# A branch hint at the head of every turn of a graph kernel's loops

## The diff under test

A helper makes the loop of one engine with the option hint_back_edge set. [...] The ten loops of the attention and the layers whose number of turns is fixed use the helper: three of each of TensorE, VectorE and ScalarE, and one of SyncE, which issues DMA transfers. The loops over leftover edges stay as they were. Nothing else changes.

```diff
+        def loop(eng, begin, end):
+
+            return nc.Fori(begin, end, engines=bass.OrderedEngineSet([eng.engine]), hint_back_edge=True)
+
...
-                with sp.Fori(2, BUCKETS - 1) as i:
+                with loop(sp, 2, BUCKETS - 1) as i:
...
-            with act.Fori(1, LEFT_AT) as b:
+            with loop(act, 1, LEFT_AT) as b:
...
-            with act.Fori(LEFT_AT, BLOCKS - 1) as b:
+            with loop(act, LEFT_AT, BLOCKS - 1) as b:
...
-                with act.Fori(2, BUCKETS - 1) as i:
+                with loop(act, 2, BUCKETS - 1) as i:
...
-            with vec.Fori(1, LEFT_AT) as b:
+            with loop(vec, 1, LEFT_AT) as b:
...
-            with vec.Fori(LEFT_AT, BLOCKS - 1) as b:
+            with loop(vec, LEFT_AT, BLOCKS - 1) as b:
...
-                with vec.Fori(2, BUCKETS - 1) as i:
+                with loop(vec, 2, BUCKETS - 1) as i:
...
-            with pe.Fori(1, LEFT_AT) as b:
+            with loop(pe, 1, LEFT_AT) as b:
...
-            with pe.Fori(LEFT_AT, BLOCKS - 1) as b:
+            with loop(pe, LEFT_AT, BLOCKS - 1) as b:
...
-                with pe.Fori(2, BUCKETS - 1) as i:
+                with loop(pe, 2, BUCKETS - 1) as i:
```

## What the kernel has to compute

```python
N, E, D, L = 6250, 200000, 128, 3
h = relu(layernorm(x))
# attention: edges come sorted by dst
hw = h @ W
score = hw[src] @ a[:D] + hw[dst] @ a[D:]
e = exp(-leaky_relu(score, 0.2)) * edge_weight
h_prime = segment_sum(e[:, None] * hw[dst], src) / segment_sum(e, src)
x = x + elu(h_prime)
# three layers over the same edges
h = relu(layernorm(x))
for i in range(L):
    msg = relu(h[src] + edge_attr)
    g = h + segment_sum(msg, dst)
    g = relu(bn(g @ W1[i] + b1[i])) @ W2[i] + b2[i]
    h = bn(g)
    if i != L - 1:
        h = relu(h)
out = x + h
```

## The kernel as it stood

| what | before |
| --- | --- |
| time, median of 3 runs | 6068.2 us |
| profiled execution: its own time, its span | 6064.3 us, 6062.6 us |
| instructions in the profile | 143637 |
| busy: TensorE, VectorE, ScalarE, GpSimd | 4352.5, 4006.5, 2712.0, 3196.2 us |
| instruction queues: q8, q14 | 80 packets, 1.31 MB; 73 packets, 0.60 MB |
| chain that ended last, by engine | PE 65%, issue 24%, DVE 5% |

### Its profile

How to read it: one execution, slowest core, us unless ns; L and a number is a source line. 1 busy time by engine, 2 the same in 40 slices (tenths; PEclk the granted TensorE clock), 3 DMA queues, 4 the chain that set the end, 5 groups by cost and what they waited for, 6 DMA issues and landing times.

```text
span 6062.6 us, 143637 instructions
## 1 busy us (share of the span) xinstructions
PE 4352.5 (72%) x50439; PEld 4180.4 (69%) x50440; DVE 4006.5 (66%) x7711; ACT 2712.0 (45%) x6908; POOL 3196.2 (53%) x2584
## 2 busy tenths in 40 slices
PE   3566645301011179999987999997999997999998
PEld 2555545300000079999987999996999996999997
DVE  7788853200000057777777888887888887888887
ACT  4899973100000057777774333334333334333334
POOL 0388880577777700000005777773666763666663
PEclk7777767655555589999998999998999999999999
DMA  9855564332222234555546888885888885888885
GB/s 132 286 194 195 173 208 139 121 109 95 97 96 103 90 117 153 152 152 153 153 126 224 267 268 269 269 267 161 273 272 270 266 270 174 265 269 269 269 277 166
DMA packets 664981, 1183.55 MB, mean 195 GB/s; under 512 B 152090, under 2 KB 489836, under 8 KB 664828
## 3 DMA queue, kind: packets, MB, share of 16 engines
q1 hardware_dynamic: 440796, 833.33, 43.5%
q10 hardware_dynamic: 142848, 181.89, 10.1%
q0 software_dynamic: 81184, 166.43, 8.2%
HBM read 966.87 MB, written 214.44 MB: 195 GB/s over the span
## 4 chain that ended last, share of the span: by engine, by line
PE 65%; issue 24%; DVE 5%; SPq 1%; DVEq 1%; ACT 1%; DMA 1%; ACTq 1%; another core or an unknown queue 0%; POOL 0%; POOLq 0%; PEld 0%; PEldq 0%
PE ps L1721 20%; PE ps L1707 14%; PE ps L1636 10%; PE ps L1623 8%; PE ps L1731 5%; PE ps L1585 2%; PE ps L1586 2%; PE ps L1575 2%; PE ps L1773 1%; DVE sums L1416 0%; DVEq L1421 0%; DVE dst_hot L1408 0%; DVE bn L1518 0%; ACTq L824 0%
## 5 line engine op out<-in xcount | busy, mean ns | idle before, releaser
L729 POOL DMA_INDIRECT unit_x<-gin_rows,unit_src x1449 | 1767.9, 1220 | 806.2 <-PE ps L1721 471.1
L682 POOL DMA_INDIRECT attr_by_slot<-abuf,ridx x1080 | 1369.3, 1268 | 543.9 <-issue 334.2
L1721 PE MATMUL ps<-dst_hot,sums 128*128 128x128 f32 x10584 | 1523.6, 284 | 151.0 <-DVE agg L1423 102.9
L938 ACT ACTIVATE sums<-sums 128x512 f32<-128x512 f32 x1512 | 836.4, 572 | 1372.1 <-issue 820.6
L1721 PEld LDWEIGHTS ps<-dst_hot,sums 128*128 128x128 f32 x10584 | 1309.0, 193 | 173.0 <-DVE agg L1423 99.2
L1707 PE MATMUL ps<-x_parts,src_turned 128*128 128x128 bf16 x15876 | 1148.9, 220 | 49.2 <-POOL x_parts L716 31.9
L1416 DVE TENSOR_TENSOR sums<-ps,sums 128x512 f32<-128x512 f32 x1512 | 909.5, 618 | 306.9 <-PE ps L1707 250.3
L1707 PEld LDWEIGHTS ps<-x_parts,src_turned 128*128 128x128 bf16 x15876 | 1028.4, 99 | 72.0 <-issue 55.8
L1623 PE MATMUL ps<-h_win,turned_hot 128*128 128x130 bf16 x7791 | 628.2, 223 | 541.3 <-issue 511.6
L1636 PE MATMUL ps<-val,src_hot 128*128 128x129 f32 x5194 | 729.1, 287 | 286.6 <-issue 285.1
L1250 DVE TENSOR_REDUCE z<-ps 128x6 f32<-128x24 f32 (+1 forms) x490 | 83.6, 179 | 1256.3 <-remote 984.7
(11 more groups left out here) (242 smaller groups left out, 4805.9 us busy)
## 6 DMA issues: line engine op xcount, KB each, us to landing
sums<-attr_by_slot SPq DMA_DIRECT2D x756, 448.0 KB
src_turned<-rows_by_group SPq DMA_DIRECT2D x756, 224.0 KB
turned_hot<-rows_by_block ACTq DMA_DIRECT2D x392, 384.0 KB
attr_by_slot<-zeros SPq DMA_DIRECT2D x36, 3136.0 KB, 26.4
unit_attr<-in_edge_attr SPq DMA_DIRECT2D x204, 448.0 KB
abuf<-in_edge_attr SPq DMA_DIRECT2D x72, 960.0 KB
unit_x<-gin_rows,unit_src POOLq DMA_INDIRECT x1449
attr_by_slot<-abuf,ridx POOLq DMA_INDIRECT x1080
```

The costliest lines, as they stand in the source:

```text
L682: pool.indirect_dma_start(out=attr_table, out_offset=bass.IndirectOffsetOnAxis(ap=ridx[:, g, t0 + t:t0 + t + 1], axis=0), in_=abuf[:, k % ...
L729: pool.indirect_dma_start(out=unit_x[:, half_place(k), t, :], out_offset=None, in_=gin_rows[n], in_offset=bass.IndirectOffsetOnAxis(ap=uni ...
L938: act.activation(attr[:, first:first + tiles, :], attr[:, first:first + tiles, :], ACT.Relu).then_inc(s_msg, 1)
L1721: ins = pe.matmul(ps[:, 7, 0:WINDOW], attr[:, b, :], dst_hot[:, HOT[c], b % G_TILES, :], start=(b == 0), stop=(b == BLOCKS - 1))
```

## Forecast, written ahead of the run

TensorE was taken to bound attention and layers; some half of 15 us of added register instructions on VectorE in the layers would arrive, so 6068 + 7 gives about 6075 us, range 6020 to 6098 us.

## On the chip

Run time stayed within half a per cent, up by 0.34%.

The changed kernel takes 6086.4 us (median of 9 runs, 6078.8 to 6101.2) where the one before, run beside it, takes 6068.4 us (10 runs): ratio 1.0034, 95% interval 1.0023 to 1.0044, or 14 to 27 us slower. The ratio answers to 20 us; the two medians differ by 18.0 us.

What follows compares the result with a forecast made beforehand.

Steps and rivals of the forecast that it cites:

- the likeliest band: Whole kernel: a time within 0.2% of the one before, given chance 0.41, against 0.24 faster and 0.35 slower.
- a price of each turn: All changed loops: the hint adds a few register instructions per turn and engine; in the layers 0.15 us a turn.
- nothing to win at the branch: TensorE's branch back in the layers: last matmuls begin at 4066.45 us, the next turn's first at 4067.17, without a gap.
- the rival's 6000 us: Layers: VectorE's late start behind its branch is part of the 1.75 us wait; 0.7 us saved in 99 turns; no separate chance.
- Register instructions of 0.15 us per turn, half of 15 us arrives.: Layers, VectorE ahead of the window addition TensorE awaits: 99 turns of 0.15 us are 15 us, some half reaching the end.
- the 7 us that the prediction ended with: Whole kernel: net loss expected from VectorE's share in the layers, added to 6068 us.
- In the attention TensorE's queue covers it.: Attention: the added register instructions are hidden by TensorE's queue, as TensorE is busy for all of 250.00 us.

## Looking back

### Why the prediction was right in its direction and wrong in its reason

The forecast was 6075 us with a range of 6020 to 6098 us; the kernel took 6086.4 us, 20 us or 0.34% more than before. The range held the time, but the likeliest band, within 0.2%, did not. That the forecast pointed the right way is in large part luck: it rests on a price of each turn, while the time shown in the traces is lost at exits of loops, which the prediction did not consider.

**Main cause.** About half of the loss is paid at two places: where TensorE leaves its loop in the first and in the third layer. There it stands still for 3.5 and 4.1 us between two matmuls of one group, because the next block of code is only then fetched (its packet comes 6.5 and 5.2 us after the exit, where it used to come in the loop's first turn), and the group behind the loop takes 27.1 and 27.7 us instead of 21.8. That is 11.2 us. Three kernels that keep the hints elsewhere and change only this loop take the stalls away and get 10 of the 20 us back: without the hint in it the ratio to the kernel before was 1.0018, with its first instruction moved to the start of a block of code 1.0017, with a hint that says "not taken" in the last turn 1.0018, against 1.0034 with all hints (measured apart from them, each beside the kernel before). The hint in that loop alone brings both stalls, and 1.0031.

**What the hint acts on.** There was nothing to win at the branch, as the prediction read from its rows: no TensorE packet of code arrives from 3300 to 4080 us of a layer's loop in either kernel, turns of the attention are as long as before (23.2 us), and the rival's 6000 us, a gain of 0.7 us in each turn, had nothing to stand on. The step that failed is that it looked for an effect at the branch back alone; that was the author's assumption, and no run shows it. In these runs the hint also changes when code is fetched. Without it, the block behind the loop was brought in during the first turn, 7.5 us ahead of the first branch back; with it, that fetch is left out until the loop is left, and with a hint that says "not taken" in the last turn it comes 7.7 us ahead of the last branch. The prediction priced 99 branches back and not the three branches that fall through.

**"Register instructions of 0.15 us per turn, half of 15 us arrives."** The instruction is smaller: one per turn, 31 ns on TensorE and 39 ns on VectorE in the trace. The layers' loops, 96 turns from window addition to window addition, took 2372.4 us after and 2371.0 us before. By times, though, the hints of VectorE, ScalarE and SyncE in the layers cost 0.17% (0.08 to 0.26%) by themselves, 5 to 16 us, which includes the 7 us that the prediction ended with. In that kernel's trace the loops are 10 us longer than in a kernel without them on the same chip; in the four other kernels that have these hints they are not. So the size of this term came out near, which may be chance: it is not shown that it is a price of each turn, and where it arises stays open.

**"In the attention TensorE's queue covers it."** TensorE stayed busy for all of 250.00 us there. What the prediction did not look at is that the first loop of the attention, of two turns, stands ahead of a wait of GpSimd: its scatters go on only when block 3 is kept. VectorE stands still for 2.7 us behind this loop, ScalarE for 1.9 us some 8 us later, and GpSimd's first scatter begins 41.3 us after its gather instead of 38.9, 2.4 us more. With the hint in VectorE's loop alone only VectorE stopped, the distance was 40.1 us and the time rose by 0.06% (-0.03 to 0.15%), so this share is small and not proven in the time. Behind the attention's second loop VectorE stops once more, for 1.4 us, and TensorE's wait for the layers' input grows by 1.5 us. This stop is in the traces of the four kernels that have all the hints in the attention (1.4 to 1.6 us) and in none of the four others.

**What stays open.** Half of the 20 us is shown at TensorE's exits. Some 4 us more are seen in the attention's traces, 2.4 us up to GpSimd's scatter and 1.5 us behind the second loop, but no run takes just these away. The rest, about 5 us, has no place. With the hint out of TensorE's loop of the layers 11 us (5 to 16) stay, of which the trace shows some 6. The medians of the partial kernels do not add up exactly either: 19 us for TensorE's hint in the layers and 10 us for the other engines' there are more than the 20 us of all ten hints together; each has an uncertainty of 5 to 6 us.

### What to carry to other kernels

Before announcing a branch back, look at the code queues while the loop runs. Here q8 had no packet from 3300 to 4080 us, with a body of 585 records, the turns got no shorter, and what the hint did was to move a fetch from 7.5 us ahead of the first branch back to 6.5 us behind the exit. Look then at what follows the loop: stops of 1.4 to 4.1 us between two instructions of one group, for which nothing was waited, stood behind the exits, and the two on TensorE (3.52 and 4.12 us) were code that came late; the instruction queue in that stretch told. Here these two were cured by a hint that knows the last turn, and by where the loop lies in its block of 256 instructions.

### What was not expected of the hardware

- The hint of the option, executed in all 33 turns and so also in the one that does not branch back, cost 5.3 to 6.5 us at the first and third exits, though the branch record itself takes some 0.2 us on TensorE in both kernels (208 ns before, 216 to 228 ns after). The loss is not at the branch but 84 and 61 instruction records behind it, at the end of the block.
- The place decides whether the late code is felt. TensorE stopped where it left the loop 84 and 61 records ahead of the block's end, and did not where it left it about 200 or 183 ahead, though the code was fetched only after the exit there too. Whether the fetch starts at the exit itself and takes its time, or at some point of the block, is not shown; only these distances were tried.
- TensorE's body of about 585 records, over two blocks of 256 long, is fetched no second time in 33 turns: no packet on q8, TensorE's code queue, from 3300 to 4080 us, in the kernel before and in the changed one.
- On a loop whose hint says "not taken" in the last turn, the packet came 7.7, 1.2 and 7.6 us ahead of the three exits, and the exits were free.
